# One transfer moved to another engine's queue, and one chain of steps set a slot earlier

## The chip, the cores and the metric

The kernel runs on one core of one Trainium2 chip. The core has five engines that run side by side and meet only at semaphores: PE (TensorE, matrix multiply), DVE (VectorE), ACT (ScalarE), POOL (GpSimd) and SP (SyncE, which here does nothing but issue transfers). The metric is the device time of one execution in microseconds (us); lower is better. A transfer (DMA) is issued by an instruction of one engine's program; other hardware then moves the data and raises a semaphore.

## The reference

The input `x` is 32 batches of 256 rows by 128 features. One attention block and one tree-shaped feed-forward block, each between layer norms (sandwich norm):

```python
x = x + layernorm(attn(layernorm(x), w_qkv, w_o))
x = x + layernorm(ffn(layernorm(x), Wq, routers, leaf_values, Wout_w, Wout_b))

# attn: 16 heads of width 8, causal, softmax(Q K^T / sqrt(8)) V, then w_o
# ffn:  gate = sigmoid((x Wq^T) routers^T)            255 gates a row
#       leaf_prob[r, leaf] = product over 8 levels of gate or 1 - gate   (256 leaves)
#       out = (leaf_prob @ leaf_values) Wout_w^T + Wout_b
```

Everything is float32.

## The kernel before

The work is a software pipeline that is written out by hand. One *step* has 12 *slots* (`SLOTS`, line 58), and each job of a batch has a *time* counted in slots from the batch's start (lines 64 to 82): the load of `x` has time 0, the store of the result time 98. So some nine batches are in flight, and a new one enters at every step; there are 32 batches and 40 steps. Time modulo 12 gives the slot in which a job is done, and each engine's program walks the steps and slots in the same order and does, in each, the jobs whose time falls there. That order is fixed per engine: an engine waits at a job until the semaphores that it names are high enough, and whatever stands behind it in its program waits too. Nothing is planned at run time.

Per batch, in order of time:

- `x` is normalised (DVE statistics, POOL reciprocal root, ACT scaling into `xn`), transposed on PE (`xT`), and multiplied with the query and key weights (`J_QK`, slot 11). The float32 result is split into three bf16 parts: ACT writes the high part (line 507), DVE the remainder `rest` (line 691, slot 0), ACT the middle part (line 512, `T_QK_MID`, slot 1), DVE the low part (line 697, `T_QK_LOW`, slot 2).
- SP stores the parts to a buffer in HBM (`spill`, line 341, slot 4) and reads them back in twelve transfers (lines 361 and 364, slot 7) into `qs` and `kd`, one stack of rows per pair of heads. SP waits for the store to land before it reads back. The same slot 0 of the next step loads another `x` (line 329); slot 2 stores a result (line 369).
- A first pass of scores (`smax`, ten *units* at slots 4 to 8, 10, 11, 0, 1, 2) only serves to find each row's maximum: PE multiplies, DVE reduces (`mx`, lines 725 to 739). DVE splits the maxima into three bf16 parts (`mparts`, lines 751 to 758, slot 2), PE transposes them (line 894, slot 5), and ACT copies them to `mrows` (line 530, slot 5).
- **SP copies `mrows` into three rows of `qs`** with two transfers (line 348, `T_MROWS` = 42, slot 6). A second pass of scores (`sexp`, ten units, from time 46 = slot 10 on) then has the maximum subtracted by the same matmul; ACT takes the exponential (`probs`, line 600).
- PE multiplies with the values (`pvps`), ACT copies the result (`oraw`), PE transposes it, DVE divides by the row sums (`onorm`, line 765, slot 4), PE transposes again (line 910, slot 6), ACT copies (`oT`, slot 6), and so on through the output projection, the second norm and the residual `x1` (POOL, line 427).
- The feed-forward: PE multiplies `x1` with the gates' weights (`J_Z`, time 79, slot 7), ACT takes the tanh into `u` (line 571, slot 7). **DVE then builds the tree's eight levels** (`tree_level`, lines 654 to 674): two levels in each of four slots from `T_TREE` = 80 on (slots 8, 9, 10, 11), the even one ahead of that slot's reduction of maxima, the odd one behind it. Level 0 waits for `u`; level k has 2 to the power k nodes for each of two row tiles, so that the last ones are the long ones. PE transposes the leaves at time 86 (slot 2, lines 939 and 940) and multiplies with the leaf values.

In a slot, PE's program has the small matrix jobs first, then the two units (one of `smax`, one of `sexp`), then the products with the values. Three banks of PSUM (`misc`) go round for the small jobs; PE waits for the bank's last reader before it writes it again.

Of the kernel before, what the change touches and what calls it, by code (L numbers as in the profile page):

```python
# [51 lines left out]
STACK = len(PARTS) * DK  # L52
MROWS = 3
# [17 lines left out]
J_M, T_MROWS = 41, 42  # L71
# [5 lines left out]
T_LN2_STATS, T_LN2_NORM, T_X1 = 68, 70, 69  # L77
T_LN3_STATS = 71
J_X1T, J_Z = 72, 79
T_TREE = 80  # L80
J_LPT, J_RET = 86, 94
T_LN4_STATS, T_LN4_NORM, T_OUT, T_STORE = 94, 96, 96, 98

# [71 lines left out]
def steps():  # L155

    for i in range(ITERATIONS):
        yield Step(i // TURN, i % TURN)


def sandwich_kernel(nc, x, w_qkv, w_o, Wq, routers, leaf_keys, leaf_values, Wout_w, Wout_b, out):
# [3 lines left out]
    with ExitStack() as ctx:  # L165
        def sb(name, shape, dt=F32):
            return ctx.enter_context(nc.sbuf_tensor(name, shape, dt))

        def sem(name):
            return ctx.enter_context(nc.semaphore(name))  # L170
# [41 lines left out]
        qs = [sb(f"qs{i}", [128, PAIRS, 256], BF16) for i in range(4)]  # L212
# [6 lines left out]
        mrows = [sb(f"mrows{i}", [MROWS * 2 * HEADS, 128], BF16) for i in range(2)]  # L219
# [45 lines left out]
        mrows_in = [sem(f"mrows_in{i}") for i in range(2)]  # L265
# [18 lines left out]
        mrows_ready = sem("mrows_ready")  # L284
# [30 lines left out]
        def m_view(slot):  # L315

            return misc[slot % MISC_BANKS][0:MROWS * 2 * HEADS, 0:64].bitcast(BF16)
# [3 lines left out]
        @block.sync  # L321
        def _(sp):
            for st in steps():
                for slot in range(SLOTS):
                    b = st.batch(slot, T_LOAD)
                    if b:
                        if b.has(XRING):
                            sp.wait_ge(x1_ready, b.count(1, 1 - XRING))
                        sp.dma_start(xin[b.eight][:, :, :], x_v[b.index]).then_inc(x_loaded[b.eight], 16)
                    if st.number == 0 and slot == T_LOAD:  # L330

                        for j, src in enumerate(w_src):
                            sp.dma_start(wraw[:, j, :], src).then_inc(w_loaded, 16)
                        sp.dma_start(rraw[:, :], routers[128:NODES, :]).then_inc(w_loaded, 16)
                        sp.dma_start(bias0[:, :], Wout_b.rearrange("(a d) -> a d", a=1)).then_inc(bias_loaded, 16)
                    b = st.batch(slot, T_SPILL)
                    if b:
                        if b.has(2):
                            sp.wait_ge(stacked[(b.four + 2) % 4], b.turns_of(4, 16 * 12, 2))
                        sp.wait_ge(lo_ready, b.count(1, 1))  # L340
                        sp.dma_start(spill[b.two].rearrange("s p t -> p s t"), parts[b.two][:, :, :]
                                     ).then_inc(spilled[b.two], 16)
                    b = st.batch(slot, T_MROWS)
                    if b:
                        sp.wait_ge(mrows_ready, b.count(1, 1))
                        for ab in range(2):
                            rows = slice(64 * ab + STACK, 64 * ab + STACK + MROWS)
                            sp.dma_start(qs[b.four][rows, :, :].rearrange("p h t -> p (h t)"),
                                         mrows[b.two][:, 64 * ab:64 * ab + 64]).then_inc(mrows_in[b.two], 16)
                    b = st.batch(slot, T_STACK)  # L350
                    if b:
                        if b.has(4):
                            sp.wait_ge(sexp_ps, b.count(UNITS, -3 * UNITS))
                        else:
                            sp.wait_ge(kd_set, b.index + 1)
                        sp.wait_ge(spilled[b.two], b.turns_of(2, 16))
                        rows_of = spill[b.two].rearrange("s (a d h) t -> a d s (h t)", a=2, d=DK)
                        for part, (row, n) in enumerate(STACK_ROWS):
                            for ab in range(2):
                                rows = slice(64 * ab + row, 64 * ab + row + DK * n)  # L360
                                sp.dma_start(kd[b.four][rows, :, :].rearrange("p h t -> p (h t)"),  # L361
                                             rows_of[ab, :, 3 + part:4 + part, :].broadcast_to([DK, n, PAIRS * 256])
                                             ).then_inc(stacked[b.four], 16)
                                sp.dma_start(qs[b.four][rows, :, :].rearrange("p h t -> p (h t)"),  # L364
                                             rows_of[ab, :, 0:n, :]).then_inc(stacked[b.four], 16)
                    b = st.batch(slot, T_STORE)
                    if b:
                        sp.wait_ge(out_ready, b.count(1, 1))
                        sp.dma_start(out_v[b.index], outb[b.two][:, :, :]).then_inc(stored[b.two], 16)
            for i in range(2):  # L370
                sp.wait_ge(stored[i], 16 * (BATCHES // 2))
# [73 lines left out]
        def _(act):  # L445
            def copy(dst, src):
                return nc.scalar.activation(dst, src, ACT.Copy)  # L447
# [36 lines left out]
            for st in steps():  # L484
                for slot in range(SLOTS):
                    b = st.batch(slot, T_LN1_NORM)
# [8 lines left out]
                    b = st.batch(slot, J_XT)  # L495
# [6 lines left out]
                    b = st.batch(slot, J_QK)  # L502
# [6 lines left out]
                    b = st.batch(slot, T_QK_MID)  # L509
# [3 lines left out]
                    b = st.batch(slot, J_V)  # L513
                    if b:
# [5 lines left out]
                        for ab in range(2):  # L520
                            rows = slice(64 - 64 * ab, 128 - 64 * ab)
# [3 lines left out]
                    b = st.batch(slot, J_M)  # L525
                    if b:
                        act.wait_ge(m_ps, b.count(1, 1))
                        if b.has(2):
                            act.wait_ge(mrows_in[b.two], b.turns_of(2, 32, 2))
                        copy(mrows[b.two][:, :], m_view(slot)).then_inc(mrows_ready, 1)  # L530
                    b = st.batch(slot, T_ORAW)
                    if b:
                        act.wait_ge(pv_ps, b.count(4, 4))
# [3 lines left out]
                    b = st.batch(slot, J_OT)  # L537
# [5 lines left out]
                    b = st.batch(slot, J_Y)  # L543
# [5 lines left out]
                    b = st.batch(slot, T_LN2_NORM)  # L549
# [6 lines left out]
                    b = st.batch(slot, J_X1T)  # L556
# [5 lines left out]
                    b = st.batch(slot, J_Z)  # L562
# [11 lines left out]
                    b = st.batch(slot, J_LPT)  # L574
# [6 lines left out]
                    b = st.batch(slot, J_RET)  # L581
# [5 lines left out]
                    b = st.batch(slot, T_LN4_NORM)  # L587
# [6 lines left out]
                    for n in range(UNITS):  # L594
                        b = st.batch(slot, T_EXP + UNIT_SLOT[n])
# [8 lines left out]
        def _(dve):  # L604
# [71 lines left out]
            for st in steps():  # L676
                for slot in range(SLOTS):
# [32 lines left out]
                    for k in range(0, LEVELS, 2):  # L710
                        b = st.batch(slot, T_TREE + k // 2)
                        if b:
# [59 lines left out]
                    for k in range(1, LEVELS, 2):  # L772
                        b = st.batch(slot, T_TREE + k // 2)
                        if b:
# [248 lines left out]
```

## Time and profile before

| | |
|---|---|
| time, median of 3 runs | 541.04 us (540.08 to 541.41) |
| the profiled execution's own time | 540.08 us |
| span of its trace, first to last instruction | 538.3 us |
| PE busy | 473.5 us (88%) |
| ACT busy | 438.3 us (81%) |
| DVE busy | 405.8 us (75%) |
| POOL busy | 183.5 us (34%) |
| share of the chain that ended last | PE 53%, DVE 24%, issue 9%, SP's queue 5%, ACT 3%, DMA 3% |

Busy shares are means over the whole span, with its filling (the first 100 us) and draining (from about 460 us on). Between these the pipeline repeats one pattern every 14.51 us, one batch each, and what a change is worth there is read from one such step. A row of a timeline begins with the start and the length of an instruction (or of a run of like ones, "x2") in us from the span's start; "[0.80 <-PE misc L910]" says that the engine was idle for 0.80 us before it and what ended that. `SPq` is the time in which SP's program is taken up with issuing a transfer, not the transfer itself.

### The profile page before, as it was taken

The page shows a single profiled execution, that of the slowest core. Times are in us where ns is not written, and L with a number is a line of the kernel's source. Part 1 is how long each engine was busy: PE and PEld are TensorE (multiplying, and loading weights), DVE is VectorE, ACT ScalarE, POOL GpSimd, SP SyncE. Part 2 cuts the span into 40 slices and gives each one's busy share as a digit, 9 for nine tenths or more (in the row PEclk, how much of TensorE's full clock was granted, in tenths as well). Part 3 has the DMA queues.
Part 4 walks back from the last instruction along what each step waited for, and adds up shares of the span by engine and source line. Part 5 has one row for each costly group of instructions (what it writes and reads, how often), then busy time and mean ns, then how long its engine had stood idle before and what let it go on. Part 6 is the DMA issues. An engine that isn't in the chain of part 4 may idle for free.

```text
span 538.3 us, 23649 instructions
## 1 busy us (share of the span) xinstructions
PE 473.5 (88%) x9075; PEld 322.5 (60%) x9075; DVE 405.8 (75%) x1468; ACT 438.3 (81%) x1226; POOL 183.5 (34%) x402
## 2 busy tenths in 40 slices
PE   1458889999999999999999999999999999999953
PEld 1334555666666666666666666666666666666643
DVE  4247677888888888888888888888888888886231
ACT  1322778899999999999999999999999999988853
POOL 6100012244334443333333443344433333233352
PEclk9998899999999999999999999999999999999985
DMA  2033333333333333333333333333333333310000
GB/s 68 29 110 92 108 116 103 93 105 104 111 110 102 95 102 112 101 101 108 103 100 104 104 108 112 112 94 101 105 110 100 104 102 105 94 54 13 12 21 19
DMA packets 59586, 49.11 MB, mean 91 GB/s; under 512 B 11090, under 2 KB 53330, under 8 KB 59474
## 3 DMA queue, kind: packets, MB, share of 16 engines
q1 hardware_dynamic: 59474, 47.60, 29.7%
q8 instruction: 72, 1.18, 0.9%
q14 instruction: 40, 0.33, 0.2%
HBM read 30.02 MB, written 16.78 MB: 87 GB/s over the span
## 4 chain that ended last, share of the span: by engine, by line
PE 53%; DVE 24%; issue 9%; SPq 5%; ACT 3%; DMA 3%; POOL 2%; DVEq 0%; POOLq 0%; ACTq 0%
PE misc L780 21%; PE smax L780 12%; PE pvps L780 7%; DVE mx L730 5%; PE sexp L780 5%; DVE mx L737 4%; PE misc L910 2%; DVE mx L725 2%; DVE mx L733 2%; PE misc L874 2%; SPq L361 2%; DVE onorm L765 2%; SPq L364 2%; PE misc L926 2%; DVE stats L646 2%
## 5 line engine op out<-in xcount | busy, mean ns | idle before, releaser
L600 ACT ACTIVATE probs<-sexp 128x512 f32<-128x512 f32 x320 | 192.6, 606 | 10.3 <-PE sexp L780 4.7
L780 PE MATMUL smax<-kd,qs 48*64 48x256 bf16 (+3 forms) x2048 | 126.2, 234 | 0.0
L780 PE MATMUL sexp<-qs,kd 51*64 51x256 bf16 (+3 forms) x2048 | 123.4, 231 | 0.0
L725 DVE TENSOR_REDUCE mx<-smax 128x2 f32<-128x512 f32 x128 | 86.1, 672 | 20.8 <-PE smax L780 20.4
L730 DVE TENSOR_REDUCE mx<-smax 128x2 f32<-128x384 f32 x128 | 70.5, 551 | 38.3 <-PE smax L780 38.1
L780 PE MATMUL smax<-mask,identb 64*64 64x256 bf16 (+1 forms) x640 | 89.0, 275 | 11.1 <-DMA qs<-spill 6.1
L780 PE MATMUL pvps<-probs,vaug 128*32 128x256 f32 (+3 forms) x2048 | 96.1, 305 | 0.0
L404 POOL TENSOR_TENSOR rstd<-vare,neghalf 128x2 f32<-128x2 f32 x128 | 89.1, 696 | 10.0
L780 PE MATMUL sexp<-identb,mask 64*64 64x256 bf16 (+1 forms) x640 | 87.7, 271 | 0.7 <-ACT probs L600 0.7
L780 PEld LDWEIGHTS smax<-kd,qs 48*64 48x64 bf16 x2048 | 88.0, 109 | 0.4
L780 PEld LDWEIGHTS sexp<-qs,kd 51*64 51x64 bf16 x2048 | 86.0, 107 | 0.0
L401 POOL TENSOR_TENSOR vare<-mv,eps 128x2 f32<-128x2 f32 x64 | 15.3, 240 | 188.7 <-DVE mv L652 188.7
L780 PEld LDWEIGHTS smax<-mask,identb 64*64 64x64 bf16 x640 | 34.6, 105 | 66.3 <-DVE mx L733 20.3
L780 PEld LDWEIGHTS pvps<-probs,vaug 128*32 128x32 f32 x2048 | 50.8, 109 | 22.7 <-ACT probs L600 10.5
L401 POOL TENSOR_TENSOR vare<-msq,eps 128x2 f32<-128x2 f32 x64 | 12.6, 197 | 119.3 <-ACT square L475 119.3
L737 DVE TENSOR_REDUCE mx<-smax 128x4 f32<-128x512 f32 x64 | 44.0, 688 | 6.1 <-PE smax L780 5.9
L780 PE MATMUL misc<-xT,wqk 128*128 128x256 f32 x128 | 39.8, 438 | 2.5 <-ACT xT L447 2.5
L668 DVE SCALAR_TENSOR_TENSOR tree<-u,tree 128x4 f32<-128x4 f32 (+2 forms) x192 | 38.8, 202 | 3.6
L672 DVE SCALAR_TENSOR_TENSOR tree<-u,tree 128x4 f32<-128x4 f32 (+2 forms) x192 | 38.1, 199 | 0.0
L475 ACT ACTIVATE square<-misc 128x128 f32<-128x128 f32 x128 | 33.9, 275 | 4.4 <-PE misc L780 4.4
L492 ACT ACTIVATE xn<-xin,nmr,rstd 128x128 f32<-128x128 f32 x64 | 27.8, 482 | 11.3 <-POOL nmr L411 11.2
L780 PE MATMUL misc<-wg,x1T 128*128 128x256 f32 x128 | 36.9, 411 | 0.0
(106 smaller groups left out, 972.7 us busy)
## 6 DMA issues: line engine op xcount, KB each, us to landing
spill<-parts SPq DMA_DIRECT2D x32, 384.0 KB, 2.7
kd<-spill SPq DMA_DIRECT2D x64, 96.0 KB
qs<-spill SPq DMA_DIRECT2D x64, 96.0 KB
xin<-in_L_attn_x_dram SPq DMA_DIRECT2D x32, 128.0 KB, 2.5
kd<-spill SPq DMA_DIRECT2D x64, 64.0 KB
qs<-spill SPq DMA_DIRECT2D x64, 64.0 KB
out_dram<-outb SPq DMA_DIRECT2D x32, 128.0 KB, 1.9
kd<-spill SPq DMA_DIRECT2D x64, 32.0 KB
```

Source lines behind the costliest of these rows:

```text
L361: sp.dma_start(kd[b.four][rows, :, :].rearrange("p h t -> p (h t)"), rows_of[ab, :, 3 + part:4 + part, :].broadcast_to([DK, n, PAIRS * 256 ...
L401: nc.gpsimd.tensor_tensor(vare[k][two][:, :], variance, eps[:, :], ALU.add).then_inc(step, 1)
L404: nc.gpsimd.tensor_tensor(rstd[k][two][:, :], vare[k][two][:, :], neghalf[:, :], ALU.pow).then_inc(step, 1)
L475: nc.scalar.activation(square[:, k // 2, b.two, t, :], src[:, 128 * t:128 * t + 128], ACT.Square, scale=float(D) ** -0.5, accum_out=msq[k] ...
L492: nc.scalar.activation(xn[b.two][:, t, :], xin[b.eight][:, t, :], ACT.Identity, bias=nmr[b.two][:, t:t + 1], scale=rstd[0][b.two][:, t:t + ...
L600: nc.scalar.activation(probs[b.two][:, n, :], sexp[n % 2][:, :], ACT.Exp, scale=float(DK) ** -0.5).then_inc(exp_done, 1)
L668: nc.vector.scalar_tensor_tensor(out=L[:, :, 2 * n:4 * n:2], in0=U[:, :, n - 1:2 * n - 1], scalar=1.0, in1=L[:, :, n:2 * n], op0=ALU.subtr ...
L672: nc.vector.scalar_tensor_tensor(out=dst, in0=U[:, :, n - 1:2 * n - 1], scalar=1.0, in1=L[:, :, n:2 * n], op0=ALU.add, op1=ALU.mult).then_ ...
L725: nc.vector.tensor_reduce(mx[b.two][:, first:first + 2, 3], S.rearrange("p (h t) -> p h t", h=2), AX_X, ALU.max).then_inc(max_done, 1)
L730: nc.vector.tensor_reduce(mx[b.two][:, first:first + 2, 2], S.rearrange("p (h t) -> p h t", h=2)[:, :, 0:192], AX_X, ALU.max)
L737: nc.vector.tensor_reduce(mx[b.two][:, first:first + 4, 1], S.rearrange("p (h t) -> p h t", h=4), AX_X, ALU.max).then_inc(max_done, 1)
L780: return nc.tensor.matmul(dst, lhsT, rhs, start=start, stop=stop, skip_group_check=True)
```

## The change

Two things. `T_TREE` goes from 80 to 79: each pair of tree levels moves one slot earlier on DVE (slots 7, 8, 9, 10 in place of 8, 9, 10, 11), so that level 0 now stands in the slot in which ACT writes `u`. And the two transfers of `mrows` are issued by ACT in place of SP, at the same time 42 (slot 6): in ACT's program they stand at the head of slot 6, behind the exponential of slot 5 and ahead of the copy `oT` and the exponential of slot 6. The wait for `mrows_ready` moves with them.

```diff
-T_TREE = 80
+T_TREE = 79
@@ sync
-                    b = st.batch(slot, T_MROWS)
-                    if b:
-                        sp.wait_ge(mrows_ready, b.count(1, 1))
-                        for ab in range(2):
-                            rows = slice(64 * ab + STACK, 64 * ab + STACK + MROWS)
-                            sp.dma_start(qs[b.four][rows, :, :].rearrange("p h t -> p (h t)"),
-                                         mrows[b.two][:, 64 * ab:64 * ab + 64]).then_inc(mrows_in[b.two], 16)
@@ scalar, behind the copy to mrows (J_M)
+                    b = st.batch(slot, T_MROWS)
+                    if b:
+                        act.wait_ge(mrows_ready, b.count(1, 1))
+                        for ab in range(2):
+                            rows = slice(64 * ab + STACK, 64 * ab + STACK + MROWS)
+                            act.dma_start(qs[b.four][rows, :, :].rearrange("p h t -> p (h t)"),
+                                          mrows[b.two][:, 64 * ab:64 * ab + 64]).then_inc(mrows_in[b.two], 16)
```

## Rows read from the trace of the kernel before

**Rows 1.** The page: busy time of the engines, and the chain's shares by engine.
```profile
PE 473.5 (88%) x9075; PEld 322.5 (60%) x9075; DVE 405.8 (75%) x1468; ACT 438.3 (81%) x1226; POOL 183.5 (34%) x402
...
PE 53%; DVE 24%; issue 9%; SPq 5%; ACT 3%; DMA 3%; POOL 2%; DVEq 0%; POOLq 0%; ACTq 0%
```

**Rows 2.** Windows: stretch, its length, busy us of each engine, clock, DMA share.
```profile
276.50:291.01 14.51, 13.94 (x284) 9.51 (x283) 12.28 (x46) 13.47 (x39) 5.47 (x12) 1.00 0.36 104
...
100.00:458.00 358.00, 343.92 (x6970) 234.59 (x6962) 302.26 (x1109) 331.30 (x936) 133.37 (x294) 1.00 0.35 104
```

**Rows 3.** The chain that ended last, within one step, 276 to 291.5 us.
```profile
277.58 0.32 DVE onorm L765
...
278.04 0.41 PE misc L910 x2
...
285.23 0.79 PE pvps L780 x24
...
287.26 0.54 DVE mx L730
```

**Rows 4.** Timeline of ACT in the same step.
```profile
276.82 0.26 ACT L447 ACTIVATE mrows<-misc 96x128 bf16<-96x128 bf16 x1
277.09 0.60 ACT L600 ACTIVATE probs<-sexp 128x512 f32<-128x512 f32 x1
278.48 0.38 ACT L447 ACTIVATE oT<-misc 128x256 f32<-128x256 f32 x1 [0.80 <-PE misc L910]
278.99 0.60 ACT L600 ACTIVATE probs<-sexp 128x512 f32<-128x512 f32 x1
...
280.25 0.82 ACT L571 ACTIVATE u<-misc,rstd 128x256 f32<-128x256 f32 x2
...
281.94 0.41 ACT L447 ACTIVATE y<-misc 128x256 f32<-128x256 f32 x1
282.21 0.64 ACT L600 ACTIVATE probs<-sexp 128x512 f32<-128x512 f32 x1
...
285.00 0.61 ACT L447 ACTIVATE parts<-misc 128x512 bf16<-128x512 f32 x1
285.48 0.62 ACT L600 ACTIVATE probs<-sexp 128x512 f32<-128x512 f32 x1
286.08 0.60 ACT L447 ACTIVATE oraw<-pvps 128x512 f32<-128x512 f32 x1
...
287.90 0.64 ACT L447 ACTIVATE parts<-rest 128x512 bf16<-128x512 f32 x1
```

**Rows 5.** Timeline of DVE in the same step.
```profile
280.54 0.56 DVE L730 TENSOR_REDUCE mx<-smax 128x2 f32<-128x384 f32 x1 [0.77 <-PE smax L780]
...
281.64 0.69 DVE L737 TENSOR_REDUCE mx<-smax 128x4 f32<-128x512 f32 x1 [0.20 <-PE smax L780]
...
283.87 0.69 DVE L725 TENSOR_REDUCE mx<-smax 128x2 f32<-128x512 f32 x1 [0.49 <-PE smax L780]
...
288.58 0.68 DVE L697 TENSOR_TENSOR parts<-rest,parts 128x512 bf16<-128x512 f32 x1
```

**Rows 6.** Timeline of SP's queue, 270 to 284 us.
```profile
271.15 0.29 SPq L361 DMA_DIRECT2D kd<-spill  x1
...
274.83 0.36 SPq L341 DMA_DIRECT2D spill<-parts  x1
277.11 1.61 SPq L348 DMA_DIRECT2D qs<-mrows  x2
278.83 0.72 SPq L361 DMA_DIRECT2D kd<-spill  x1
```

**Rows 7.** Issues by line: count, KB each, median us from issue to landing.
```profile
spill<-parts SPq DMA_DIRECT2D x32, 384.0 KB, 2.7
```

**Rows 8.** Timeline of SP's queue while the pipeline fills.
```profile
48.13 0.38 SPq L341 DMA_DIRECT2D spill<-parts  x1
50.33 1.62 SPq L348 DMA_DIRECT2D qs<-mrows  x2
52.05 0.73 SPq L361 DMA_DIRECT2D kd<-spill  x1
...
102.92 1.60 SPq L348 DMA_DIRECT2D qs<-mrows  x2
```

**Rows 9.** The same queue near the end.
```profile
451.31 1.59 SPq L348 DMA_DIRECT2D qs<-mrows  x2
```

**Rows 10.** Waits between 20 and 100 us: total, times, longest.
```profile
PEld smax L780 <- DMA qs<-spill: 6.9, 4, 4.9
```

**Rows 11.** Waits over the whole span.
```profile
DVE tree L662 <- ACT u L571: 13.2, 4, 3.9
```

## The prediction

> **What bounds the kernel now.** I read the page's busy shares and its chain first: PE is busy for 88% and holds 53% of the chain, but DVE holds 24% of it, so no single engine explains the time [rows 1]. Then I cut out one step by windows: the pattern repeats every 14.51 us, with PE busy for 13.94, ACT for 13.47 and DVE for 12.28 of that [rows 2]. ACT, which the page shows at 81% of the span, is at 93% here: the page's mean hides how little room it has.
>
> Then the chain within that step, to see who sets the 14.51. It runs from DVE's `onorm` (ends 277.90) to PE's transpose L910 (278.04 to 278.45), stays on PE through the products with the values that start at 285.23 and end at 286.02, and goes over to DVE at 287.26, where DVE is late and stays so until the next `onorm` [rows 3]. The timelines of ACT and DVE show a second way round: ACT's `oraw` starts at 286.08, just behind PE, the middle part of the split ends at 288.54 (287.90 + 0.64), and DVE's L697, which needs it, starts at 288.58 [rows 4, 5]. L697 carries no wait in brackets, since DVE comes free at about the same moment: both ways round are within 0.04 us of each other. A gain on DVE ahead of L697 is therefore worth at most 0.04 us a step unless ACT's part comes earlier too; and the way by PE and ACT is untouched by DVE's tree.
>
> **The tree a slot earlier.** It removes and adds no instruction. From 280.54 (the reduction of slot 7) to 287.26 DVE has 6.72 us, of which it waits 0.20 and 0.49 [rows 5], so 6.03 of work. After the change level 0 stands ahead of the reduction of slot 7 and waits for `u`, which ends at 281.07 (280.25 + 0.82) [rows 4]; the reduction behind it waits too. DVE then starts at about 281.11 and, with the two waits filled by levels, ends at 287.14: 0.12 us early. Behind the waiting DVE instruction nobody suffers: PE needs the reduction of slot 7 only for its unit of slot 10, whose own reduction starts at 283.87. The gain is between 0 (the tie at L697 above) and 0.12 us a step; I take 0, since the tie is read from rows that touch. The price is new: DVE's work now hangs on `u`, thus on ACT. If `u` is later by e, this way round takes 14.51 - 0.12 + e. While the pipeline drains, DVE waits for `u` anyway [rows 11], and nothing changes.
>
> **The two issues on SP.** SP loses 1.61 us per batch and the wait for `mrows` [rows 6]. Its read-back of the stacks can then start when the store has landed: issued at 274.83, landing after 2.7, that is 277.5 in place of 278.83 [rows 6, 7]. In the repeating part PE does not wait for those stacks, so this is worth nothing. While the pipeline fills it is: PE waited for stacks four times, 6.9 us in all [rows 10]. There the store of 48.13 lands at 50.83 and the stacks are issued at 52.05, behind the `mrows` issue [rows 8]; 1.1 us after allowing for SP's own step of 0.11. The next batch saves about the same again but not on top, as its store waits for DVE and not for SP. I take -1.1 us once.
>
> **The two issues on ACT.** The trace shows no transfer issued by ACT. The nearest row is the same pair on SP, 1.61 us; the lowest is a simple issue, 0.29 each, 0.58 for two [rows 6]. I take 1.61, as shapes and sizes are the same. In front of them stands `mrows` (ends 277.08); behind them in ACT's program wait `oT`, the exponential of slot 6, `xn`, then `u`. ACT now idles 0.80 us ahead of `oT` [rows 4], and that idle time is the cover.
> - If the issue starts when `mrows` is done, as on SP (277.11), and runs beside the exponential of slot 5, it ends at 278.72 and, with the 0.11 that SP took to its next instruction [rows 6], `oT` starts at 278.83 in place of 278.48: 0.35 late.
> - If it starts only when that exponential ends (277.69), `oT` starts at 279.41: 0.93 late.
>
> How much of a delay is absorbed? `oT` is a copy like `y`, which lets the next instruction start after 0.27; the exponential of slot 6 starts 0.51 behind `oT`, so 0.24 is slack. The exponential at 285.48 takes 0.48 (the spacing from 285.00) and `oraw` starts at 286.08: 0.12 more [rows 4]. So `u` is late by the delay less 0.24, and `oraw` by the delay less 0.36. Put into both ways round: by DVE 14.51 - 0.12 + (delay - 0.24), by ACT 14.51 + (delay - 0.36). They agree: what exceeds 0.36 is lost, in every step.
>
> There is one more meeting. SP's stacks now start at 277.5, in the middle of ACT's two issues. No row shows two queues issuing at once. Below, they don't disturb each other (0); above, ACT's second issue waits for one whole issue of SP (0.72) [rows 6]. I take 0.29, the length of the simplest issue, as the part that must be had alone: the delay is 0.35 + 0.29 = 0.64, and 0.28 us of it is lost per step.
>
> The Trainium skill speaks to both points. Advanced Engine Details and Errata, Sequencer Loop, says that other engine instructions can be queued and run while the sequencer executes a control instruction in its own code; by that rule the first bullet holds and not the second. Perfetto Trace Analysis, Per-instruction lifecycle (DMA Instruction, HWDGE), says that the descriptor generator is one block, shared by the issuing sequencers and locked for exclusive use until an issue's descriptors are made; by that rule, with the lock held throughout, the upper end of the meeting holds, and the sum would be that of the upper end below. No row here shows either.
>
> **The sum.** The step repeats from the `mrows` issue at 102.92 to that at 451.31, (451.31 - 102.92) / 14.51 = 24 steps, so 25 issues [rows 8, 9]; in the four before and three after, ACT has more room, and I count nothing. 25 x 0.28 = 7.0; less 1.1: +5.9 us on the profiled execution's own 540.08 gives 546.0. That execution was the fastest of three, 0.96 under the median; on the median it is 546.9. I forecast 546.5.
>
> **Rivals.**
> - *Fully hidden.* The two queues don't meet and the delay is 0.35: nothing is lost, the filling gives 1.1: 539.0 (539.9 on the median). For it: the 0.80 idle time and the two slacks fit by 0.01. Against it: that is no margin, and ACT at 93% has nowhere else to catch up.
> - *ACT stands still.* The issue waits for the exponential of slot 5: 0.93 - 0.36 = 0.57 x 25 = 14.3 - 1.1: 553.3. With the whole SP issue in the way instead, 0.35 + 0.72 - 0.36 = 0.71 x 25 = 17.8: 556.8. For it: the bounds above. Against it: nothing but that ACT's starts lie closer together than the lengths of its instructions (0.48 against 0.60 us), so its program runs ahead of its arithmetic.
> - *Not slower: the tie at L697 is loose.* If the middle part is really ready before DVE needs it, and ACT's issue is as short as 0.58, the delay is 0 and the tree's 0.12 counts: 25 x 0.12 = 3.0, with the filling 4.1: 536.0. It decides where the issue ends before 278.48, that is at 0.68 us each or less. For it: simple issues take 0.29. Against it: the same shape took 1.61 a pair on SP, from first to last batch [rows 8, 9].
>
> **How the numbers follow.** Within 0.3% is within 1.6 us, about what a measurement of this kernel can tell from no change. Forecast 0.40, standing still (with the whole issue of SP) 0.14, fully hidden 0.30, loose 0.16. The forecast and standing still are slower but for 0.02 where the meeting is short; hidden is same in 0.22, faster in 0.08 where some of the tree's gain comes through; loose is all faster. So faster 0.24, same 0.24, slower 0.52. The range reaches from 536.5, near the loose end, to 556, near the upper end of standing still. The forecast's own range, with the meeting between 0.1 and 0.6, is 541 to 554.
>
> **What would show it.** In ACT's timeline: two issues behind `mrows`, of about 0.8 us each; their start against the end of `mrows` (277.08 here) and of the exponential; the second longer than on SP if the queues meet. `oT` starting 0.6 us behind PE's L910 instead of 0.03. DVE's level 0 with a wait for `u`, and L697 with a wait for ACT. In windows: a step of 14.8 us. SP's first stack issue 2.7 us behind its store. I am wrong if the step stays at 14.5 or falls, if the issues on ACT are short, or if PE comes to wait for something off this chain, such as `qs` with the subtracted maxima.

## The result and the profile after

The changed kernel takes 549.78 us (median of four runs, 548.48 to 551.21); the kernel before, in the same runs, 541.22. The ratio is 1.0154, with a 95% interval from 1.0122 to 1.0186: slower by 8.6 us on the medians. The profiled execution has a span of 546.3 us, 8.0 more than before.

The page of the profile shows DVE with 12 us more work, PE with 4 us more and ACT with 3 us less, and a chain that has gone over from PE (53% before) to DVE [rows 1]:

```profile
PE 477.5 (87%) x9075; PEld 322.5 (59%) x9075; DVE 418.0 (77%) x1468; ACT 435.0 (80%) x1226; POOL 180.5 (33%) x402
...
DVE 38%; PE 20%; issue 19%; ACT 13%; ACTq 3%; DMA 3%; SPq 2%; POOL 2%; DVEq 0%; POOLq 0%
...
L668 DVE SCALAR_TENSOR_TENSOR tree<-u,tree 128x4 f32<-128x4 f32 (+2 forms) x192 | 53.2, 277 | 4.7
```

The number of DVE's instructions is the same (1468), so some of them take longer. The last row says which: L668 had 38.8 us and a mean of 202 ns before, on its page. The groups by line, with shapes kept apart, narrow it down to one shape, level 6 of the tree. First its row before, then after; 27 of the 32 records after are over 0.8 us, the other five 0.29:

```profile
L668 DVE SCALAR_TENSOR_TENSOR tree<-u,tree 128x128 f32<-128x128 f32 x32 | 8.7, 271 | 0.0
L668 DVE SCALAR_TENSOR_TENSOR tree<-u,tree 128x128 f32<-128x128 f32 x32 | 23.7, 740 | 1.1
```

From one `mrows` copy to the next a step now takes 14.84 us, in windows 0.33 more than before [rows 2], with DVE's busy time up by 0.40:

```profile
267.12:281.96 14.84, 14.13 (x287) 9.53 (x285) 12.68 (x46) 13.33 (x38) 5.37 (x12) 1.00 0.35 102
```

Over the 24 steps from the fifth `mrows` copy to the 29th that makes 24 x 0.33 = 7.9 us. The start up to the first `mrows` and the filling from it to the fifth are 0.5 us longer each, and the rest after the 29th is 0.9 us shorter. With 7.9 that makes the 8.0.

What is beside level 6? Here are DVE, POOL, ACT, PE and SP in that step (start and length, to be read beside [rows 4 to 6]):

```profile
271.17 0.17 DVE L662 TENSOR_SCALAR tree<-u 128x2 f32<-128x2 f32 x1 [1.36 <-ACT u L571]
...
274.03 0.82 DVE L668 SCALAR_TENSOR_TENSOR tree<-u,tree 128x128 f32<-128x128 f32 x1
274.77 0.28 DVE L672 SCALAR_TENSOR_TENSOR tree<-u,tree 128x128 f32<-128x128 f32 x1
274.98 0.68 DVE L725 TENSOR_REDUCE mx<-smax 128x2 f32<-128x512 f32 x1
...
278.95 0.68 DVE L697 TENSOR_TENSOR parts<-rest,parts 128x512 bf16<-128x512 f32 x1
```
```profile
273.98 0.72 POOL L420 TENSOR_TENSOR x<-xin,yn 128x256 f32<-128x256 f32 x1 [0.81 <-ACT yn L474]
```
```profile
266.85 0.27 ACT L440 ACTIVATE mrows<-misc 96x128 bf16<-96x128 bf16 x1
267.12 0.60 ACT L600 ACTIVATE probs<-sexp 128x512 f32<-128x512 f32 x1
267.15 1.53 ACTq L529 DMA_DIRECT2D qs<-mrows  x2
268.78 0.38 ACT L440 ACTIVATE oT<-misc 128x256 f32<-128x256 f32 x1 [1.06 <-PE misc L910]
```
```profile
268.07 0.41 PE L910 MATMUL misc<-ident,onorm 128*128 128x128 f32 x2 [0.23 <-DVE onorm L765]
```
```profile
267.66 0.69 SPq L354 DMA_DIRECT2D kd<-spill  x1
```

Level 6 begins at 274.03, 0.05 us behind POOL's addition of `x1`, which reads two tensors in SBUF (the memory on the chip that holds the tiles) and writes a third. Its second half, L672, has the same shape and takes 0.28. Nothing is shown as idle: the profile shows the longer DVE instruction as busy. Before the change, the addition had the reduction of 283.87 beside it [rows 5], which reads PSUM (the banks that PE writes), and level 6 came when it was over:

```profile
283.93 0.73 POOL L427 TENSOR_TENSOR x<-xin,yn 128x256 f32<-128x256 f32 x1 [0.81 <-ACT yn L481]
```
```profile
285.20 0.27 DVE L668 SCALAR_TENSOR_TENSOR tree<-u,tree 128x128 f32<-128x128 f32 x1
```

The other rows show ACT's two issues, the first of them beside the exponential of slot 5, `oT` 0.30 us behind PE's L910 (268.07 + 0.41) and 0.10 behind the end of the issues (267.15 + 1.53), and SP's stack issue beside ACT's second one, neither of them longer for it.

### The profile page after: what moved, and what is told of

Same layout as the page of the kernel before. It is cut to its first block, busy times and chain, and to the rows that moved or that the text cites. A ratio compares the mean times of both kernels' runs of the same rounds, so it can differ in the third digit from the quotient of the medians.

```text
span 546.3 us, 23649 instructions
## 1 busy us (share of the span) xinstructions
PE 477.5 (87%) x9075; PEld 322.5 (59%) x9075; DVE 418.0 (77%) x1468; ACT 435.0 (80%) x1226; POOL 180.5 (33%) x402
## 4 chain that ended last, share of the span: by engine, by line
DVE 38%; PE 20%; issue 19%; ACT 13%; ACTq 3%; DMA 3%; SPq 2%; POOL 2%; DVEq 0%; POOLq 0%
DVE mx L730 6%; DVE mx L737 5%; PE misc L780 5%; PE smax L780 5%; ACT u L571 4%; DVE tree L672 4%; DVE tree L668 3%; DVE rest L691 3%; ACT xn L485 3%; DVE mx L725 3%; ACT probs L600 3%; ACTq L529 3%; DVE mx L733 2%; PE pvps L780 2%; PE sexp L780 2%
## 5 line engine op out<-in xcount | busy, mean ns | idle before, releaser
L780 PE MATMUL smax<-mask,identb 64*64 64x256 bf16 (+1 forms) x640 | 89.4, 276 | 15.6 <-DMA qs<-spill 4.9
L394 POOL TENSOR_TENSOR vare<-mv,eps 128x2 f32<-128x2 f32 x64 | 12.4, 195 | 202.1 <-DVE mv L652 202.1
L668 DVE SCALAR_TENSOR_TENSOR tree<-u,tree 128x4 f32<-128x4 f32 (+2 forms) x192 | 53.2, 277 | 4.7
L394 POOL TENSOR_TENSOR vare<-msq,eps 128x2 f32<-128x2 f32 x64 | 13.9, 218 | 117.7 <-ACT square L468 117.7
L662 DVE TENSOR_SCALAR tree<-u 128x2 f32<-128x2 f32 x32 | 5.4, 170 | 49.6 <-ACT u L571 49.6
L440 ACT ACTIVATE oT<-misc 128x256 f32<-128x256 f32 x32 | 12.3, 383 | 32.3 <-PE misc L910 32.3
L672 DVE SCALAR_TENSOR_TENSOR tree<-u,tree 128x4 f32<-128x4 f32 (+2 forms) x192 | 37.8, 197 | 0.0
```

The source lines that it names most:

```text
L394: nc.gpsimd.tensor_tensor(vare[k][two][:, :], variance, eps[:, :], ALU.add).then_inc(step, 1)
L668: nc.vector.scalar_tensor_tensor(out=L[:, :, 2 * n:4 * n:2], in0=U[:, :, n - 1:2 * n - 1], scalar=1.0, in1=L[:, :, n:2 * n], op0=ALU.subtr ...
L672: nc.vector.scalar_tensor_tensor(out=dst, in0=U[:, :, n - 1:2 * n - 1], scalar=1.0, in1=L[:, :, n:2 * n], op0=ALU.add, op1=ALU.mult).then_ ...
L780: return nc.tensor.matmul(dst, lhsT, rhs, start=start, stop=stop, skip_group_check=True)
```

## The experiments

Theory P: the tree's earlier place puts level 6 beside POOL's addition, and the addition holds it up. Rival A: ACT's lost time is what costs, as predicted.

**One half of the change each.** `e1` moves only the tree, `e2` only the issue:

```diff
# e1: the kernel before (mrows on SP) with
-T_TREE = 80
+T_TREE = 79
# e2: the changed kernel (mrows on ACT) with
-T_TREE = 79
+T_TREE = 80
```

> The kernel before with T_TREE = 79 alone; the transfers of mrows stay on SP. In the changed kernel the tree's level 6 (L668, 128x128) takes 0.82 us instead of 0.27 and begins 0.05 us behind POOL's addition of x1. Theory P (DVE's level 6 is held up by that addition, 0.55 us in each step): level 6 still at 0.8 us, a step of 14.8 us as in the changed kernel, 8 us more in all, about 548. Rival A (what ACT loses by issuing, as the prediction had it): nothing on ACT has changed, so a step of 14.5 us and 540 to 541.

> The kernel before with the mrows transfers issued by ACT alone; T_TREE stays 80. Theory P: level 6 stays at 0.27 us, the late oT (about 0.3 us behind PE) is absorbed, a step of 14.5 us; 541 to 542, with up to 1 us lost while the pipeline fills. Rival A: a step of 14.8 us and 548 to 550.

Measured: `e1` 547.65 us, ratio 1.0121 (1.0090 to 1.0153), a step of 14.84 us. `e2` 542.50 us, ratio 1.0021 (0.9997 to 1.0045), a step of 14.52 us. `e2` is 0.5 us above the top of what was expected. Rows of `e1`: DVE's level 6 and POOL's addition, with nothing changed on ACT.

```profile
273.98 0.82 DVE L668 SCALAR_TENSOR_TENSOR tree<-u,tree 128x128 f32<-128x128 f32 x1
...
273.93 0.73 POOL L427 TENSOR_TENSOR x<-xin,yn 128x256 f32<-128x256 f32 x1 [0.80 <-ACT yn L481]
```

So the whole loss in the repeating part belongs to the tree, and the issue on ACT is hidden there: rival A is out. What `e2` loses, if anything, it loses outside that part (below).

**The collision taken away, all else kept.** In `e3` and `e4` level 6 stands behind the reduction of its slot; `e3` issues `mrows` on ACT, `e4` on SP. The first loop below stands ahead of the reduction, the second behind it.

```diff
-                    for k in range(0, LEVELS, 2):
+                    for k in range(0, LEVELS - 2, 2):
...
-                    for k in range(1, LEVELS, 2):
+                    for k in (1, 3, 5, 6, 7):
```

> The changed kernel with level 6 of the tree moved behind the reduction of its slot (both halves of level 6, then level 7), so that it begins about 0.6 us later, when POOL's addition is over; same instructions, same issuing engines. Theory P: level 6 back at 0.27 us, a step of 14.4 to 14.5 us, 540 to 542. Rival A: a step of 14.8 us, 549 to 550. Rival B (DVE is late because level 0 waits for u in slot 7): as A, since that wait stays.

> The kernel before with T_TREE = 79 and level 6 behind the reduction of its slot; mrows on SP. Theory P: a step of 14.4 to 14.5 us, 538 to 541: at best a little under the kernel before, since ACT's middle part (L512) and not DVE then holds L697. Rival A: the same 540. Rival B: 548.

Measured: `e3` 539.73 us, ratio 0.9970 (0.9948 to 0.9993); `e4` 538.49 us, ratio 0.9953 (0.9937 to 0.9969), the fastest kernel here. Both have a step of 14.51 to 14.52 us in all but one of the steps. Rows of `e4`:

```profile
284.40 0.72 POOL L427 TENSOR_TENSOR x<-xin,yn 128x256 f32<-128x256 f32 x1 [0.80 <-ACT yn L481]
...
284.35 0.69 DVE L725 TENSOR_REDUCE mx<-smax 128x2 f32<-128x512 f32 x1
284.95 0.32 DVE L668 SCALAR_TENSOR_TENSOR tree<-u,tree 128x128 f32<-128x128 f32 x1
...
288.69 0.28 DVE L733 TENSOR_REDUCE mx<-smax 128x2 f32<-128x128 f32 x1
289.05 0.69 DVE L697 TENSOR_TENSOR parts<-rest,parts 128x512 bf16<-128x512 f32 x1
```
```profile
288.38 0.63 ACT L447 ACTIVATE parts<-rest 128x512 bf16<-128x512 f32 x1
```

The reduction now runs beside the addition, and level 6 is at 0.32. Level 0 still waits 1.33 us for `u`, as in the changed kernel, so that wait was not the cost either (rival B of the expectation). And the last rows show where DVE's gain ends: reductions of L733's shape let the next one start after 0.20, so DVE was free at 288.89, but L697 began at 289.05, just behind ACT's middle part, which ends at 289.01 (288.38 + 0.63).

**The held instruction, cut and moved.** `e5` takes the changed kernel and writes POOL's addition as two of half the width. `e6` takes `e4` and does the addition twice, the second once the first has ended, so that POOL reaches the moved levels again. Shortened:

```diff
# e5
-nc.gpsimd.tensor_tensor(x1, xin, yn, ALU.add)
+nc.gpsimd.tensor_tensor(x1[...][:, 0, :], xin[...][:, 0, :], yn[...][:, 0, :], ALU.add)
+nc.gpsimd.tensor_tensor(x1[...][:, 1, :], xin[...][:, 1, :], yn[...][:, 1, :], ALU.add)
# e6, ahead of the same addition
+nc.gpsimd.tensor_tensor(x1, xin, yn, ALU.add)
```

> The changed kernel with POOL's addition of x1 written as two additions of 128 columns each. If DVE's level 6 is held for the length of one POOL instruction (theory P), it now gets in between the two or waits out a shorter one: L668 128x128 at 0.4 to 0.65 us instead of 0.82, a step of 14.5 to 14.7 us, 542 to 547. If both halves are served before DVE is, nothing changes: 0.8 us and 549 to 550. If the length of level 6 has nothing to do with POOL, the same 549 to 550.

> The kernel of e4 (T_TREE = 79, level 6 behind the reduction, mrows on SP, 538.5 us) with POOL's addition of x1 done twice, so that POOL reads SBUF until 0.7 us later and the moved level 6 meets it again. Theory P: level 6 and level 7 (L668 and L672) are held up again, by 0.4 to 0.7 us in a step; of that L697's tie with ACT takes 0.2: a step of 14.75 to 15.0 us, 545 to 552. Rival C (level 6 is slow only because of its place in DVE's program): 0.32 us as in e4 and 538 to 541.

Measured: `e5` 549.22 us, ratio 1.0146 (1.0129 to 1.0164); `e6` 550.11 us, ratio 1.0150 (1.0129 to 1.0171). DVE and POOL in `e5`:

```profile
289.68 0.56 DVE L669 SCALAR_TENSOR_TENSOR tree<-u,tree 128x128 f32<-128x128 f32 x1
290.16 0.55 DVE L673 SCALAR_TENSOR_TENSOR tree<-u,tree 128x128 f32<-128x128 f32 x1
...
289.63 0.46 POOL L420 TENSOR_TENSOR x<-xin,yn 128x128 f32<-128x128 f32 x1 [0.81 <-ACT yn L475]
290.05 0.50 POOL L421 TENSOR_TENSOR x<-xin,yn 128x128 f32<-128x128 f32 x1
```

Each instruction of level 6 is held by one half of the addition: DVE gets in between the two and is caught again by the second. I had the length of L668 right (0.4 to 0.65) and the time wrong, since I forgot that the second half waits for the next DVE instruction in line. In `e6` the second addition catches another one:

```profile
290.39 0.29 DVE L676 SCALAR_TENSOR_TENSOR tree<-u,tree 128x128 f32<-128x128 f32 x1
290.71 0.83 DVE L676 SCALAR_TENSOR_TENSOR right<-u,tree 128x256 f32<-128x256 f32 x1
...
290.40 0.86 POOL L431 TENSOR_TENSOR x<-xin,yn 128x256 f32<-128x256 f32 x1
```

Level 6 stays short, level 7 (`right`) takes 0.83 in place of 0.43, and the step is 14.76 to 14.77 us. POOL's second addition itself takes 0.86 instead of 0.72, having started while DVE was inside L676: the hold works both ways. So it is not the place in DVE's program that makes an instruction long (rival C), but the addition beside it.

**Towards a faster kernel.** If L697's wait is all that holds `e4` at 14.51, then moving L697 back a slot should free DVE's gain.

```diff
-J_QK, T_QK_REST, T_QK_MID, T_QK_LOW, T_SPILL, T_STACK = 11, 12, 13, 14, 16, 19
+J_QK, T_QK_REST, T_QK_MID, T_QK_LOW, T_SPILL, T_STACK = 11, 12, 13, 15, 16, 19
```

> The kernel of e4 with T_QK_LOW = 15 instead of 14: DVE's L697 one slot later, behind the reduction and the split of the maxima of slot 2, so that it no longer stands and waits for ACT's middle part. If the tie at L697 holds e4 at 14.51 us a step, the step falls to about 14.3 (DVE's work from u to onorm without a gap plus the way from onorm to u), 532 to 536. If something else holds 14.51 (PE at 13.9 us busy, or the later store of the stacks), 537 to 540.

> The same with mrows issued by ACT (the kernel of e3 with T_QK_LOW = 15). If the issue on ACT stays hidden: a step of 14.3 to 14.4 us and 534 to 537; its first issue of 2.1 us costs about 1 us while the pipeline fills. If ACT, with 1.5 us of issue in a shorter step, becomes the one that holds: 14.5 us and 538 to 541.

Measured: 547.04 us, ratio 1.0107 (1.0051 to 1.0162), and 546.36 us, ratio 1.0081 (1.0050 to 1.0112). Both missed, and on the wrong side. A row of `e7` shows part of the reason:

```profile
296.03 0.69 DVE L737 TENSOR_REDUCE mx<-smax 128x4 f32<-128x512 f32 x1 [0.16 <-PE smax L780]
297.52 0.68 DVE L697 TENSOR_TENSOR parts<-rest,parts 128x512 bf16<-128x512 f32 x1
```

With L697 gone from the head of slot 2, DVE gets to the slot's reduction before PE has its scores, waits 0.16 us, and then has L697 still to do, now ahead of `onorm`. L697 had been filling the time that PE needs. Most steps take 14.61 us, which is 24 x 0.1 = 2.4 us. But from the fifth `mrows` copy to the 29th `e7` needs 4.1 us more than `e4`: six of its 24 steps take 14.9 to 15.3, where `e4` has one of 15.1. SP's store of the parts now goes out 0.4 us ahead of the `mrows` copy where it was 2.0 ahead in `e4`, the stacks come later, and PE waits for them, which between 107 and 452 us it never does in `e4` or before. That is the later store that the expectation named as the other possibility. The wait in `e7`:

```profile
PEld smax L780 <- DMA qs<-spill: 3.0, 6, 0.9
```

In `e8` the same wait is 1.2 us in four. The profiled `e7` is 8.6 us longer than the profiled `e4`. Of that, 4.1 us are those steps, 3.5 the way from the first `mrows` copy to the fifth, and about 0.5 each the start and the end. Here are windows of `e7` and then of `e4` while the pipeline fills (length, busy time and count of PE, PEld, DVE, ACT and POOL, granted clock, DMA share, GB/s):

```profile
50.00:67.00 17.00, 14.61 (x200) 8.92 (x200) 11.95 (x32) 7.75 (x16) 2.23 (x7) 0.51 0.36 104
```
```profile
50.00:67.00 17.00, 14.27 (x281) 8.77 (x281) 12.66 (x34) 10.31 (x23) 2.55 (x8) 1.00 0.31 96
```

PE is as busy in both, but at a granted clock of 0.51 in `e7`, which is the 1.2 GHz level, and with 81 matmuls fewer. At some 20 a microsecond, as `e4` runs later, that is 4 us of work, enough for the 3.5 of the filling. Whether the edit brought the lower clock about isn't shown: PE's wait for the stack ahead of that stretch was 4.9 us in `e7` and 4.8 in `e4`. What stands is that the step became longer, not shorter.

**Filling.** In `e9` SP issues the first four batches' `mrows`, and ACT the others; otherwise it is `e3`.

```diff
+                    if b and not b.has(4):    # on SP
...
-                    if b:
+                    if b and b.has(4):        # on ACT
```

> The kernel of e3 (mrows issued by ACT, T_TREE = 79, level 6 late), but the first four batches' mrows are issued by SP as before. In e3 the fifth mrows comes at 105.2 us, in e4 (all on SP) at 103.1, and in e3 PE once waits 1.4 us for the first mrows to land, which it never does in e4. Theory F (issuing from ACT costs while the pipeline fills: the first issue is slow, 1.3 us, and its packets meet those of the stacks that SP now issues beside it): the fifth mrows at 103 to 104 us, 537.5 to 538.7, as e4. Rival G (the 2 us come from something else, such as ACT's later issues): 105 us and 539.5 to 540 as e3.

Measured: 539.95 us, ratio 0.9963 (0.9949 to 0.9976); the ratios of `e3` and `e4` lie within that interval. The fifth `mrows` came at 103.9 us, as theory F had it, and the time was that of rival G, so neither is shown. Nor do the traces decide. From the first `mrows` copy to the fifth it takes 52.5 us in `e9` and 52.6, 53.5 and 53.1 in three others that fill from SP (before, `e1`, `e4`), against 55.5, 55.3 and 53.2 in three that fill from ACT (`e3`, `e2`, after). (The kernels with further edits go both ways: `e6` and `e7` from SP 54.8 and 56.5, `e5` and `e8` from ACT 53.7 and 56.5.) That looks like a price of ACT's issues, until the granted clock is read beside it. `e3` and then `e4`:

```profile
36.00:44.00 8.00, 7.23 (x58) 4.48 (x60) 4.78 (x12) 1.42 (x4) 1.27 (x4) 0.50 0.37 111
...
50.00:68.00 18.00, 15.57 (x229) 9.65 (x229) 10.55 (x29) 7.55 (x16) 2.55 (x8) 0.50 0.29 87
```
```profile
36.00:44.00 8.00, 6.92 (x54) 4.21 (x54) 4.78 (x12) 1.26 (x3) 1.28 (x4) 1.00 0.40 122
...
50.00:68.00 18.00, 15.17 (x285) 9.44 (x285) 13.34 (x34) 10.87 (x23) 2.55 (x8) 1.00 0.32 97
```

`e3` ran two stretches at the 1.2 GHz level, and in the second one got through 56 matmuls fewer, some 3 us of work. `e2` was at that level from 52 to 66 us, before and after from 49 to 59 (after from 36 to 46 too), `e1`, `e4` and `e9` not at all there. Executions of one kernel differ in it: the mean granted clock of `e3`'s ten goes from 0.956 to 0.991. So of these seven the two long fillings are those with the most time at the lower clock behind the first `mrows`, and one execution each can't part ACT's price from it. One wait is ACT's alone, though: PE waiting for `mrows` to land. From 20 to 110 us it is 0.6 us in after, 1.4 in `e3` and 2.2 in `e2`, and no kernel that fills from SP shows it. PE's waits in `e3` and then in `e2` (total, times, longest):

```profile
PE sexp L780 <- DMA qs<-mrows: 1.4, 1, 1.4
```
```profile
PE sexp L780 <- DMA qs<-mrows: 2.2, 2, 1.1
```

The medians, over many executions, put the issue on ACT at 1.2 to 1.4 us for the whole kernel (`e3` against `e4`, `e2` against before), with `e2`'s interval just touching no change. That is the size of this wait, but PE waited less for the stacks in the same filling, 4.9 us in `e2` and in `e3` where it was 6.9 before and 7.5 in `e4`. So this wait alone doesn't account for the price, and what does stays open.

## Why the prediction came out as it did

The sum came to +5.9 us (546.5 was forecast), and 8.6 were measured (549.78). That the two are near is luck: the cost that was forecast, *25 x 0.28 us from the meeting of two queues*, did not happen, and another, which the sum put at nothing, stood in its place. The step of 14.8 us that I had named as a sign came from elsewhere, and the other signs say so: `oT` was 0.30 us late and not 0.6, the second issue was no longer than on SP, and L697 began at 278.95 without a wait for ACT. By its own steps:

- *What bounds the kernel*: held as far as was tried. In `e4` DVE came to L697 earlier, the instruction began just behind ACT's middle part, and the step stayed at 14.51 us.
- *The tree a slot earlier, 0 to 0.12 us gained, no one suffers*: this is the step that failed. I asked who waits for the moved instructions, and not what they run beside. Moved by a slot, level 6 met POOL's `x1` addition: 0.55 us longer. By the sum's own form: from level 0 to the reduction behind `rest` it took 6.46 us (271.17 to 277.63), so 5.91 without the collision and not 6.03, and 14.51 - 0.24 + 0.03 (what `u` is late) + 0.55 = 14.85. Measured: 14.84.
- *The issue on ACT, 0.81 us each*: held, a little shorter at 0.73 (median); it starts as `mrows` ends (267.15), beside the exponential, and `oT` is 0.30 us behind PE, where 0.35 was forecast for that case. So the *fully hidden* rival was right on ACT in the repeating part: `e2`, with the issue alone, repeats every 14.52 to 14.53 us. Its time was not right: `e2` took 542.5 and not 539.9, since the filling gave nothing. The Trainium skill, Advanced Engine Details and Errata, Sequencer Loop, says that other engine instructions can be read and queued while the sequencer executes a control instruction itself. The trace agrees for the exponential ahead of the issues, which ran beside them; the copy `oT` behind them never began before they ended, but 0.10 us after (268.68 to 268.78).
- *The meeting of the two queues, 0 to 0.72 us, taken as 0.29*: 0. SP's issue at 267.66 ran for 0.69 us beside ACT's second, which took 0.73. The Trainium skill's rule in Perfetto Trace Analysis, Per-instruction lifecycle, of a generator locked for one issue is not borne out here: neither is longer than alone (0.73 on ACT with and without SP beside it, 0.72 on SP before).
- *The filling, -1.1 us*: missed. PE did wait less for the stacks, 5.3 us in two waits where it was 6.9 in four [rows 10], but nothing was gained by it: the start and the filling were 0.5 us longer each (the start with 10 us more at the lower clock), and the medians put the issue on ACT at a loss of 1.2 to 1.4. ACT's very first issue took 1.33 us, and PE waited for `mrows` to land, which I had named as a sign of being wrong.

Could it have been seen? Yes, in the trace of before. The tree's L672 had a median of 178 ns and one instruction of 752. Here is that one, while the pipeline fills, and POOL beside it:

```profile
95.39 0.75 DVE L672 SCALAR_TENSOR_TENSOR tree<-u,tree 128x64 f32<-128x64 f32 x1
```
```profile
95.30 0.76 POOL L427 TENSOR_TENSOR x<-xin,yn 128x256 f32<-128x256 f32 x1 [0.81 <-ACT yn L481]
```

The Trainium skill has a rule for it: SBUF — State Buffer, section SBUF: two separate sides, says that VectorE and GpSimd share a pair of SBUF ports as an exclusive lock, held for the whole instruction by whichever starts first, and that a VectorE operation with two SBUF inputs needs it against a GpSimd operation that reads SBUF. POOL's wide additions agree: the tree's operations (two SBUF inputs) were held, for 0.55 us by the full addition and some 0.28 by each half, and reductions (one input, from PSUM) were not, as L733 here, which began 0.11 us behind the start of a wide addition and took no longer than elsewhere. POOL's narrow operations don't agree: `rstd`, with both inputs in SBUF, took 0.70 us, and level 6 ran beside it at its 0.27 (285.20, above), as in 30 of before's 32 batches. There the measurement decides, as far as POOL's recorded spans go: not every POOL operation that reads SBUF holds the tree for its whole length. Both from before:

```profile
287.61 0.73 POOL L441 TENSOR_TENSOR outb<-x,retn 128x256 f32<-128x256 f32 x1
284.89 0.70 POOL L404 TENSOR_TENSOR rstd<-vare,neghalf 128x2 f32<-128x2 f32 x1
```
```profile
287.72 0.28 DVE L733 TENSOR_REDUCE mx<-smax 128x2 f32<-128x128 f32 x1
```

No run here changed the number of inputs alone, so the port itself is the skill's explanation; that the addition holds the tree up is shown.

## What to carry to other kernels

When an instruction is moved, list what each other engine does at its new time, not only who waits for it. In this kernel the tree's DVE operations, which have two SBUF inputs, were held up beside a wide POOL addition; the loss shows as a longer instruction and not as idle time, so compare an instruction's longest record with its median before you move its group. And a forecast that hits the time says nothing of its reason: only the two halves of the change run apart showed which one cost.

## What the runs showed of the hardware that was not expected

- An issue on ACT overlaps the arithmetic ahead of it and not that behind it: a pair of 1.50 to 1.53 us began beside an exponential of 0.60, and the next copy began 0.10 us after the pair's end, 0.30 behind its input.
- ACT's first issue of the run took 1.33 us, the others 0.73; SP's for the same transfer 0.75. Two queues issuing at once did not lengthen each other.
- The tree's operations and POOL's wide addition hold each other up per instruction and both ways: POOL's addition took 0.86 us in place of 0.72 where DVE came first. POOL's narrow `rstd` of 0.70 us did not hold level 6.
- The granted clock at the start differs between executions: 0.50 for 18 us in one kernel and 1.00 in another, with PE busy for 15.6 and 15.2 us of them. Single traces of a pipeline's filling can't be compared without it.
